# A graph network kernel whose dense passes take their column blocks in groups of three and four instead of four and three

### What is the reference?

```python
h = relu(layernorm(x))
# layer 0: messages summed over edges, twice, then two linear layers with batch norm and relu
edge_new  = segment_sum(messages, dst);  aggregate = segment_sum(edge_new[dst], src)
# layer 1: three times, over the same edges
for li in range(3):
    agg = segment_sum(out[row] * norm[:, None], col)      # norm = dinv[row] * w * dinv[col]
    out = out + relu(((1 - 0.9) * agg + 0.9 * x0) @ conv_w[li])
# layer 2: attention over the heads, from gathered rows
# layer 3: sum over edges of sigmoid(a1[row] + a2[col]) * x0_j[col], plus x0
```

### What was edited?

The constant that lists the groups, as (first block, number of blocks), now has three blocks in the first group and four in the second. It holds for all five passes. The first group has units of 2 and 1 blocks and 6 banks, the second units of 2 and 2 blocks and 8 banks.

```diff
-GROUPS = ((0, 4), (4, 3))
+GROUPS = ((0, 3), (3, 4))
```

### Where does the old version spend its time?

The page is one execution under the profiler, slowest core; times in us unless marked ns, Lnnn a source line. Parts: engine busy times, 40 slices in busy tenths (PEclk is TensorE's granted clock), DMA queues, the critical chain, the costliest instruction groups (busy, mean ns, idle before and its releaser), DMA issues. The chain is left out here.

```text
span 3485.8 us, 39858 instructions
## 1 busy us (share of the span) xinstructions
PE 2426.4 (70%) x12431; PEld 1973.0 (57%) x12431; DVE 2364.7 (68%) x4528; ACT 1370.4 (39%) x2812; POOL 1755.0 (50%) x1293
## 2 busy tenths in 40 slices
PE   4658753555555544777201999879999999945998
PEld 3522213555555533566101896468888988934788
DVE  4879955888888878888941544344565576536788
ACT  2258843555455521000000435424433433333766
POOL 0257888777777777888887777730000000034000
PEclk7779875555555556898555999889999999977999
DMA  9994335676676677776323873256546645540455
GB/s 373 348 363 49 27 27 125 187 189 189 180 192 191 186 180 159 184 192 183 43 17 56 194 181 60 1 116 181 175 125 171 193 122 165 150 94 19 119 171 178
DMA packets 342210, 527.96 MB, mean 151 GB/s; under 512 B 146074, under 2 KB 227795, under 8 KB 334963
## 3 DMA queue, kind: packets, MB, share of 16 engines
q1 hardware_dynamic: 192868, 443.50, 40.2%
q0 software_dynamic: 135920, 61.56, 16.4%
q10 hardware_dynamic: 13214, 20.35, 1.8%
HBM read 376.73 MB, written 148.53 MB: 151 GB/s over the span
## 5 line engine op out<-in xcount | busy, mean ns | idle before, releaser
L1125 PE MATMUL banks<-rows_r,lhs_r 128*128 128x448 f32 x3500 | 900.0, 372 | 175.6 <-issue 130.6
L1125 PEld LDWEIGHTS banks<-rows_r,lhs_r 128*128 128x128 f32 x3500 | 668.8, 191 | 244.5 <-issue 165.4
L720 POOL DMA_INDIRECT counts<-wts x391 | 633.4, 1620 | 313.5 <-issue 142.2
L733 POOL DMA_INDIRECT weights<-wts x391 | 621.1, 1589 | 162.4 <-issue 159.6
L1125 PE MATMUL banks<-ring_r,lhs_r 128*128 128x448 f32 x1750 | 526.3, 371 | 0.0
L540 DVE SCALAR_TENSOR_TENSOR ring_r<-ring,dinv,rows_r 128x896 fp32r<-128x896 f32 (+1 forms) x300 | 303.8, 1034 | 315.9 <-ACT rows_r L527 315.8
L1213 PE MATMUL banks<-lhs_r,oT 128*128 x440 | 216.6, 492 | 410.4 <-DVE reg L1591 288.3
L741 POOL DMA_INDIRECT reg<-tab_p,w x440 | 429.8, 977 | 134.1 <-issue 122.2
L527 ACT ACTIVATE rows_r<-ring,dinv 128x896 fp32r<-128x896 f32 (+1 forms) x300 | 285.0, 951 | 405.8 <-PE banks L1125 353.8
L791 POOL DMA_INDIRECT el<-tab_l,base_i x25 | 24.2, 967 | 800.9 <-DMA tab_l<-reg 793.6
L1213 PEld LDWEIGHTS banks<-lhs_r,oT 128*128 128x128 f32 x440 | 138.2, 314 | 436.2 <-issue 436.1
(11 more groups left out here) (267 smaller groups left out, 4037.5 us busy)
## 6 DMA issues: line engine op xcount, KB each, us to landing
ring<-weights SPq DMA_DIRECT2D x225, 448.0 KB, 3.3
ring<-counts SPq DMA_DIRECT2D x150, 448.0 KB, 3.8
zbuf<-reg SPq DMA_DIRECT2D x220, 256.0 KB
reg<-zbuf SPq DMA_DIRECT2D x55, 1024.0 KB, 4.9
counts<-ring SPq DMA_DIRECT2D x25, 1568.0 KB, 16.6
weights<-ring SPq DMA_DIRECT2D x25, 1568.0 KB
ring<-weights SPq DMA_DIRECT2D x75, 224.0 KB, 3.3
dr<-low_rows_d SPq DMA_DIRECT2D x55, 256.0 KB, 5.7
```

Source lines behind the costliest of these rows:

```text
L720: pool.indirect_dma_start(counts, bass.IndirectOffsetOnAxis(ap=ix_c[:, k:k + 1], axis=0), vals_c[:, k:k + 1], None, compute_op=ALU.add).th ...
L733: pool.indirect_dma_start(weights, bass.IndirectOffsetOnAxis(ap=ix_w[:, k:k + 1], axis=0), vals_w[:, k:k + 1], None, compute_op=ALU.add).t ...
L1125: m = pe.matmul(bank[:, 0:BLK], lhs[part], rows[:, c:c + BLK], start=first, stop=last)
```

### What were the times without the change?

| what | value |
|---|---|
| time, median of 3 runs | 3491.37 us (3483.91 to 3492.38) |
| the profiled execution: its time, its span | 3487.59 us, 3485.8 us |
| mean granted TensorE clock | 0.777 |
| TensorE matmul busy | 2426.4 us (70%) |
| VectorE busy | 2364.7 us (68%) |
| ScalarE busy | 1370.4 us (39%) |
| GpSimd busy | 1755.0 us (50%) |
| HBM traffic | 151 GB/s over the span |
| chain that ended last | TensorE 28%, of it line L1125 (the dense passes) 24% |

### Faster or slower?

The edit hardly moved the run time (+0.39%).

The changed kernel took 3501.98 us (median of 11 runs, 3497.5 to 3510.24) against 3490.64 us (median of 11, 3481.22 to 3498.83) for the kernel before: a ratio of 1.0039, 95% interval 1.0027 to 1.0051. It is slower by about 11 us, and the range forecast (3482 to 3501) just misses it.

A forecast was written before the change was run, and what follows sets the result against it. TensorE was taken as the bound inside a pass, so only the seams could move: turns +2.4, starts -2.6, end of the last pass +0.6, in sum +0.4 us, giving 3491.8 us, range 3482 to 3501.

The forecast's parts named there:

- A few us there are hidden.: First pass: VectorE idled 13.55 us for rows at the next pass's start, so a few us are covered; nothing in the sum.
- Turns between the groups: Four later passes, first group to second: later drain and bank waits outweigh two free banks; 0.6 us worse each, 2.4 us.
- Starts of the third and fourth pass: `agg11` and `agg12`: the second unit waits for two fewer banks; net gain 1.3 us each, 2.6 us.
- The end of the last pass: After the last dense pass: one or two more copies, 0.6 us worse.
- The strongest way to slower: Four turns: fragmented waits keep TensorE at 1.2 GHz, 3.4 us a turn, about 3505 us; slower by over 0.3%: chance 0.12.

### Why was the prediction wrong?

The prediction was 3491.8 us, no change, in a range of 3482 to 3501 us; the kernel took 3501.98 us, 1.0039 of before (1.0027 to 1.0051).

**The main cause.** In the first dense pass the new order gives the second group units of two blocks only. VectorE then makes one subtraction of 128x896 every 2.48 us, and a scatter of edge weights that GpSimd starts in the middle of one is held to its end, and only then goes on. From 2012 to 2125 us this made 2108 ns a scatter in the mean instead of 1656 ns, 43 instead of 53 of them in the same 113 us. The second dense pass can't load its rows before the last scatter has landed, and in the profiled executions that scatter started at 2313.88 us instead of 2295.85 us. With VectorE's subtractions taken out of that group the scatters took 1546 ns, the last one started at 2290.99 us and the kernel took 0.9997 of before (0.9987 to 1.0007). With the new groups in the first pass alone the kernel took 1.0053 of before; with them in the other four passes alone, 1.0005 (0.9995 to 1.0015). With the new groups everywhere and VectorE's subtractions made two by two in the second group of the first pass, it took 1.0012 (1.0000 to 1.0024), with the same loads and the same work.

**The step that failed: "A few us there are hidden."** The prediction put the first pass at nothing in its sum. VectorE had idled 13.55 us at the start of the second pass, for rows whose weights were still being scattered. That was read as slack of the first pass, and for TensorE and VectorE it is: the first pass itself took 229.0 us instead of 221.1 us, and that was covered; with VectorE's subtractions made two by two it took 231.4 us, and the second pass still began 0.9 us earlier than in the kernel before. But the idle time says that another engine ends this stage, here GpSimd with its scatters, and whatever delays that engine has no slack at all. The prediction never asked what the new units do to the scatters beside them: the 18 us by which the last scatter moved were missing from the sum. The rows of the kernel before had the hint: its page of the profile gives the scatters of `weights` a mean of 1589 ns where an undisturbed one takes 1.54 or 1.55 us in the timeline, and the code pairs VectorE's subtractions in the first group of the first pass and nowhere else. Taking that pairing out of the kernel before cost 1.0030 (1.0018 to 1.0041), with stretches of scatters of 2.13 us. The pairing is bound to the first group by its index; the change moved the group of two-block units out from under it.

**Turns between the groups, forecast as 0.6 us worse each: right.** Over the four later turns, the 12 matmuls before and the 150 after each took together 152.5 us in the mean of three profiled executions with the old groups there (151.1 to 154.0), and 155.4 us in the mean of four with the new ones (154.6 to 156.6): 0.7 us worse each. The turn of the second pass alone would mislead. There TensorE's waits for banks sum to 2.3 us, against 2.6 us before, but in three other kernels with the new groups there they sum to 3.4 to 3.7 us.

**Starts of the third and fourth pass, forecast as 1.3 us better each: right in kind, too small.** The last wait for a bank ended 9.0 us after the third pass's first matmul instead of 12.7 us. The first 150 matmuls of the two passes took together 78.9 us in the mean with the new groups, against 83.2 us: 2.2 us better each. The end of the last pass, forecast as 0.6 us worse, was 0.15 us worse. These seams come to about 1 us faster where the sum had +0.4 us, and the kernel with the new groups in the four later passes alone took between 2 us less and 5 us more than before, which fits both.

**The strongest way to slower, 3505 us by a slow TensorE clock after the turns,** came near the time by another road, and that is luck. The granted clock from the first matmul of the second pass to the end was 0.93 in both kernels, and after the turn of the second pass 562 matmuls of the changed kernel took 203 ns each.

**Who waits for whom.** The subtraction reads two operands in SBUF, and scatters that started within one took 2.18 us instead of 1.55. The Trainium skill, page "SBUF — State Buffer", section "Who interferes with whom", states that a VectorE instruction with two SBUF inputs contends with a GpSimd instruction that reads SBUF, and that the order of issue decides who blocks. The traces agree for scatters that start after the subtraction. The other way round no run shows a hold: in the changed kernel 61 subtractions of 128x896 in the first pass started while a scatter ran, and each took 1.08 to 1.10 us, as those that started beside none. The same section infers that descriptor generation isn't stalled by such a two-input instruction, since it needs the write side only; here the indirect DMAs of GpSimd, whose indices lie in SBUF, were held, and the measurement decides. Which step of such a DMA waits, no run here separates.

**What stays open** is the size. The profiled pair differs by 23.5 us and the medians by 11.3 us, while the new groups in the first pass alone cost 18.8 us in another series. How long the two engines stay in step may vary from execution to execution, but only single executions have traces, so this was not shown.

### What carries over to other kernels?

An engine's idle time is slack for that engine alone: find the one that ends the stage, and ask what the change does to its neighbours in time. Where indirect DMAs of GpSimd run on the critical path, VectorE instructions with two SBUF operands beside them can be a cost. Here, making the subtractions two by two won nearly all of it back (1.0012 of before instead of 1.0039), and with copies on ScalarE in their place nothing was lost (0.9997). When a constant is reordered, look for conditions elsewhere that name a position (here "first group") but mean a property (units of equal width).

### What did the runs show of the hardware?

A scatter that starts within a VectorE subtraction of two SBUF operands is held by the time that the subtraction still has to run. In the first pass of four profiled kernels (the kernel before, the changed one, and these two with the pairing put in and taken out), 175 scatters had no VectorE instruction running 0.12 us after their start: none took over 1.6 us, and their mean is 1.55 us. Of the 63 in the changed kernel that had one, 49 took over 1.7 us. Where the subtraction still had 0.63 or 0.64 us to run from that moment, the scatter took 0.62 to 0.65 us longer. The 0.12 us is fitted to these traces. One scatter, begun 0.10 us into the first of two subtractions back to back, was held through both and took 3.40 us.

It is not any VectorE instruction that holds a scatter. While VectorE drains banks, one of its operands lies in PSUM, and a scatter beside it takes its usual time. GpSimd and VectorE in the kernel before:

```profile
2035.01 1.55 POOL L733 DMA_INDIRECT weights<-wts  x1 [0.30 <-issue]
```

```profile
2033.20 4.82 DVE L1739 SCALAR_TENSOR_TENSOR reg<-banks,neg_a,reg 128x448 f32<-128x448 f32 x8
```

The same holds earlier in the trace, beside the 128x2048 instructions of line 1664, which take the larger of an operand in SBUF and one in PSUM: in the traces of the kernel before and the changed one, 56 scatters started while such an instruction had 0.2 to 2.2 us left to run, and none took over 1.57 us.

Two engines of different period, 1.85 us for a free scatter and 2.48 us for a unit, can fall in step and stay so, since being held sets the start of the next scatter: from 2060 to 2070 us each one starts 0.34 us into a subtraction. Two subtractions back to back, 2.10 us every 4.95 us, hold VectorE nearly as long as two single ones of 1.09 us, and yet the scatters beside them took 1695 ns instead of 2108. Of those that started from 2012 to 2125 us, 19 of 50 took over 1.7 us with the pairs and 37 of 42 without; it was 10 of 52 in the kernel before.
